# An adapter layer and an fp8 layer on eight cores: bias and x rows of the outputs are added up at another time and place

## The diff under test

`res` gets a set of places for the first pass: 104 and 108 KiB (the second buffer of rounded x, last read in chunk 5), 196 (B's low part) and 192 (B's high part, read last by the candidate's products). SyncE loads bias into the first three once chunk 5 is done, and into the fourth once the row of W and B has landed; GpSimd adds the x rows accordingly. `cand_w` and `cand_h` get other places, and the candidate's products are written over `cand_x`, not into `cand_terms`.

```diff
-    cand_h = at("cand_h", 96, [P, D], f32)
-    cand_terms = at("cand_terms", 100, [P, D + ROWS], f32)
-    cand_w = at("cand_w", 104.5, [P, D + ROWS], f32)
+    cand_h = at("cand_h", 180, [P, D], f32)
+    cand_w = at("cand_w", 96, [P, D + ROWS], f32)
...
-    res = [at(f"res_{j}", kib, [P, D], f32) for j, kib in enumerate((144, 156, 192, 196))]
+    res = [[at(f"res_{run}_{j}", kib, [P, D], f32) for j, kib in enumerate(places)]
+           for run, places in enumerate(((104, 108, 196, 192), (144, 156, 192, 196)))]
...
-            def bias_and_out(run):
-
-                sp.wait_ge(scales_ready, 2 * run + 2)
-                for j in range(PER_CHUNK):
-                    sp.dma_start(res[j][:, :], bias).then_inc(res_landed[j], 16)
+            def load_bias(run, j):
+                sp.dma_start(res[run][j][:, :], bias).then_inc(res_landed[j], 16)
+
+            def outputs_stored(run):
+
                 if run:
+                    sp.wait_ge(scales_ready, 2 * run + 2)
+                    for j in range(PER_CHUNK):
+                        load_bias(run, j)
...
-            bias_and_out(0)
+            sp.wait_ge(h_ready, PER_CHUNK * (OWN - 1))
+            sp.wait_ge(squared, 2 * (OWN - 1))
+            for j in range(PER_CHUNK - 1):
+                load_bias(0, j)
+
+            sp.wait_ge(cand_h_done, len(CAND_PARTS))
+            sp.wait_ge(cand_w_landed, 16)
+            load_bias(0, PER_CHUNK - 1)
+            outputs_stored(0)
...
+            def add_x_rows(j):
+                row = own_rows[Q_ORDER[j]]
+                pool.wait_ge(res_landed[j], 16)
+                nc.gpsimd.dma_start(res[0][j][:, :], x_rows[row:row + SEQ, :],
+                                    accum_op=ALU.add).then_inc(res_ready[j], 16)
+
+            for j in range(PER_CHUNK - 1):
+                add_x_rows(j)
             pool.wait_ge(h_ready, PER_CHUNK * OWN)
...
-            for j in range(PER_CHUNK):
-                row = own_rows[Q_ORDER[j]]
-                pool.wait_ge(res_landed[j], 16)
-                nc.gpsimd.dma_start(res[j][:, :], x_rows[row:row + SEQ, :],
-                                    accum_op=ALU.add).then_inc(res_ready[j], 16)
+            add_x_rows(PER_CHUNK - 1)
...
-                summed = nc.vector.scalar_tensor_tensor(cand_terms[:, part], cand_x[:, part], 1.0, cand_w[:, part],
+                summed = nc.vector.scalar_tensor_tensor(cand_x[:, part], cand_x[:, part], 1.0, cand_w[:, part],
```

More of the change, by code:

```diff
@@ L416, in bias_and_out @@
                         sp.wait_ge(out_ready, outputs * run + 2 * j + n + 1)
-                        sp.dma_start(out[tok(Q_ORDER[j]), part], res[j][:, part]).then_inc(stored, 16)
-            bias_and_out(0)
+                        sp.dma_start(out[tok(Q_ORDER[j]), part], res[run][j][:, part]).then_inc(stored, 16)
+            sp.wait_ge(h_ready, PER_CHUNK * (OWN - 1))
[6 more added lines that the diff above has]
+            outputs_stored(0)
             sp.wait_ge(again_ready, 1)
@@ L431, in _ @@
                     sp.dma_start(cand_x[:, 0:D], x_rows[r * SEQ:(r + 1) * SEQ, :]).then_inc(every_landed, 16)
-                bias_and_out(1)
+                outputs_stored(1)
                 sp.wait_ge(stored, 2 * 16 * outputs)
@@ L1429, in outputs_of @@
                         dve.wait_ge(own_landed_again[Q_ORDER[j]], 16)
-                        then(nc.vector.tensor_tensor(res[j][:, :], res[j][:, :], h_own[:, Q_ORDER[j], :], ALU.add))
+                        then(nc.vector.tensor_tensor(res[1][j][:, :], res[1][j][:, :], h_own[:, Q_ORDER[j], :], ALU.add))
                     for n, part, ps in out_parts(j):
                         dve.wait_ge(out_done, outputs * run + 2 * j + n + 1)
-                        nc.vector.scalar_tensor_tensor(res[j][:, part], ps, rescale[:, 0:1], res[j][:, part],
+                        nc.vector.scalar_tensor_tensor(res[run][j][:, part], ps, rescale[:, 0:1], res[run][j][:, part],
                                                        ALU.mult, ALU.add).then_inc(out_ready, 1)
```

## What the kernel has to compute

```python
H = einsum('btd,od->bto', x, W)
delta = einsum('btr,bor->bto', einsum('btd,brd->btr', x, A[idx]), B[idx]) * s[idx]
h = H + delta
amax_x, amax_w = max(abs(h)), max(abs(weight))
x_scale, w_scale = amax_x / 358.4, maximum(amax_x, amax_w) / 358.4
ffn = einsum('bsd,od->bso', q_dq(h, x_scale), q_dq(weight, w_scale)) + bias   # q_dq: to fp8 e4m3 and back
return x + ffn
```

## Where the time went without the edit

| | |
|---|---|
| time, median of 3 runs | 222.78 us (222.64 to 223.13) |
| the profiled execution | 222.4 us, slowest core's span 220.1 us |
| spans of the cores | 218.6 to 220.1 us |
| granted clock of TensorE | 0.992 to 0.998 of full |
| PE, DVE, ACT, POOL busy | 203.1, 145.1, 110.1, 67.1 us |
| `res<-in_bias`, 4 of 512 KB | 7.3 us from issue to landing (median) |
| `res<-in_x_rows`, 4 of 512 KB | 8.8 us |
| `out<-res`, 7 of 256 KB | 5.2 us |

### Its profile

One profiled execution on the slowest core, in us unless ns is written; L12 is line 12 of the kernel. 1 busy time (PEld: TensorE's weight loads), 2 busy tenths in 40 slices (PEclk: granted clock), 3 DMA queues, 4 the chain that ended last, 5 costly groups with the idle time before them and its releaser, 6 DMA issues.

```text
span 220.1 us, 2652 instructions; the slowest of 8 cores (218.6 to 220.1 us)
## 1 busy us (share of the span) xinstructions
PE 203.1 (92%) x992; PEld 121.0 (55%) x992; DVE 145.1 (66%) x223; ACT 110.1 (50%) x114; POOL 67.1 (31%) x43
## 2 busy tenths in 40 slices
PE   0299998999999999999999999999999999999990
PEld 0278775644444444444444444478777888874550
DVE  0266597736684583597492785988995436699870
ACT  2366564567596558586575618721500230098510
POOL 0299998022553253253262010030001001005000
PEclk9999999999999999999999999999999999999998
DMA  5999999408999998148057000030000202159996
GB/s 64 309 316 317 337 354 267 156 2 246 317 304 290 317 314 287 39 135 269 28 170 234 24 24 3 0 95 0 3 0 6 91 3 51 56 195 246 212 264 239
DMA packets 11264, 36.24 MB, mean 165 GB/s; under 512 B 1392, under 2 KB 1904, under 8 KB 11248
## 3 DMA queue, kind: packets, MB, share of 16 engines
q1 hardware_dynamic: 9360, 30.19, 43.6%
q0 software_dynamic: 1600, 5.31, 9.9%
q10 hardware_dynamic: 288, 0.52, 1.2%
HBM read 33.66 MB, written 2.36 MB: 164 GB/s over the span
## 4 chain that ended last, share of the span: by engine, by line
PE 70%; DMA 16%; DVE 6%; SPq 3%; issue 1%; ACT 1%; POOL 0%; POOLq 0%
PE h_ps L567 38%; DMA w_land<-in_W 8%; PE h_ps L731 7%; PE h_ps L569 7%; PE side L546 5%; DMA res<-in_x_rows 5%; DMA res<-in_bias 4%; PE side L551 2%; PE h_ps L812 2%; SPq L372 2%; PE h_ps L586 1%; DVE w_lo L1169 1%; DVE tok_max L1146 1%; SPq L368 1%; PE h_ps L608 1%
## 5 line engine op out<-in xcount | busy, mean ns | idle before, releaser
L567 PE MATMUL h_ps<-w,x 128*128 128x512 f16 x384 | 86.8, 379 | 0.3 <-DVE tok_max L1146 0.3
L567 PEld LDWEIGHTS h_ps<-w,x 128*128 128x128 f16 x384 | 37.0, 98 | 45.7 <-issue 1.1
L1146 DVE TENSOR_REDUCE tok_max<-h_ps 128x1 f32<-128x1024 f32 x29 | 34.8, 1220 | 25.8 <-PE h_ps L586 20.3
L569 PE MATMUL h_ps<-w_hi,x_hi 128*128 128x512 f32 x112 | 29.6, 409 | 9.4 <-ACT w_hi L935 9.4
L916 ACT ACTIVATE sq<-x 128x2048 bf16<-128x2048 f16 x12 | 22.9, 1906 | 21.8 <-DVE sq_sum L1152 21.8
L569 PEld LDWEIGHTS h_ps<-w_hi,x_hi 128*128 128x128 f32 x112 | 21.5, 196 | 14.8 <-DVE x_hi L1217 9.4
L444 POOL TENSOR_SCALAR w<-w_land 128x1024 f16<-128x1024 f32 x8 | 25.4, 3196 | 8.9 <-DMA w_land<-in_W 8.9
L908 ACT ACTIVATE x<-x_land 128x1024 f16<-128x1024 f32 x24 | 24.0, 1047 | 4.1 <-DMA x_land<-in_x_t 4.1
L466 POOL DMA_INDIRECT b_packed<-b_rows,packed_rows x10 | 10.4, 1045 | 48.8 <-PE h_ps L586 42.0
L1151 DVE TENSOR_TENSOR sq<-sq 128x1024 bf16<-128x1024 bf16 x16 | 17.2, 1076 | 5.3 <-ACT sq L916 5.3
L476 POOL TENSOR_TENSOR w_sq_sum<-w_sq_sum,w_sq 128x1152 bf16<-128x1152 bf16 x7 | 16.6, 2374 | 0.5 <-ACT w_sq L922 0.4
(11 more groups left out here) (204 smaller groups left out, 257.1 us busy)
## 6 DMA issues: line engine op xcount, KB each, us to landing
x_land<-in_x_t SPq DMA_DIRECT2D x31, 512.0 KB, 7.6
weight_f<-in_weight SPq DMA_DIRECT2D x8, 512.0 KB, 15.6
w_land<-in_W SPq DMA_DIRECT2D x7, 512.0 KB, 13.7
res<-in_bias SPq DMA_DIRECT2D x4, 512.0 KB, 7.3
res<-in_x_rows POOLq DMA_DIRECT2D x4, 512.0 KB, 8.8
out<-res SPq DMA_DIRECT2D x7, 256.0 KB, 5.2
a_land<-in_A SPq DMA_DIRECT2D x1, 512.0 KB, 17.4
b_land<-in_B SPq DMA_DIRECT2D x1, 512.0 KB, 19.0
```

What stands on the lines that cost most here:

```text
L567: nc.tensor.matmul(ps[:, hs], x_16[:, c % 2, k, tok(j)], w_16[:, k, hs], start=k == 0, stop=False)
L569: nc.tensor.matmul(ps[:, hs], x_hi[:, k, tok(j)], w_hi[:, k, hs], start=k == 0, stop=False)
L1146: nc.vector.tensor_reduce(tok_max[:, n:n + 1], h, AX.X, ALU.max, apply_absolute_value=True).then_inc(screened, 1)
```

## Timing with the edit

The kernel needs nearly the same time, 0.41% less.

| | before | after |
|---|---|---|
| time, median | 222.86 us | 221.92 us |
| ratio of the two | | 0.9959, 95% interval 0.9945 to 0.9974 |
| the profiled execution's slowest core | 220.1 us (core 3) | 220.0 us (core 5) |
| PE's last product on that core ends | 214.56 us | 214.74 us |
| stores' time from issue to landing there, median | 5.1 us | 2.9 us |

The kernel became faster by 0.4%, some 0.9 us. The two profiled executions end almost alike: PE's first product starts between 7.7 and 9.7 us into a core's span, differently from core to core and from one execution to the next, and PE's last product ends between 212.7 and 215.3 us. So the ends are compared from PE's last product on.

A forecast was written before the change was run, and what follows sets the result against it. The prediction took PE to bound the kernel up to the last outputs. At the end, 0.04 us from VectorE's wait and 1.2 us from earlier stores summed to about 1.25 us, giving 221.5 us, within 221.0 to 222.5.

The forecast's parts named there:

- The sum: At the kernel's end: 0.04 us from the wait plus 1.2 us from the stores, about 1.25 us, giving 221.5 us.
- The size: At the end: the last 128 KB moves by about 216.9 instead of 218.1 us, some 1.2 us earlier.
- The bound: Up to the last outputs the kernel is bound by PE, whose order the change leaves alone.
- VectorE's wait for x rows of the last sequence is worth 0.04 us: At the end: VectorE waits 1.48 us, but its last step starts just after PE ends; removal frees about 0.04 us.
- The stores find empty queues, which is the larger part: Behind 209 us: with x rows moved early, stores no longer share queues and end some 1.2 us earlier.
- Cores that don't wait for x rows have the same crowded end: At the end: cores without the wait for x rows were taken to have equally crowded queues; no separate size.
- Three bias loads and three adds in chunk 6 cost nothing: Between about 127 and 143 us: 3 MB moved off the path; nothing changes if the queue clears by the gather.
- The estimate of 12 us: In chunk 6: the three bias loads and three adds, 3 MB at 246 GB/s, take 12 us.
- The way to 223.8 us: Chunk 7: adds overrun, gather lands some 5 us late, about 1.5 us reaches the end; slower by over 0.2%: 0.07.

## Review

### Why the prediction came out as it did

*The sum (221.5 us, 1.25 us faster).* The kernel took 221.92 us against 222.86, 0.94 us faster: inside the range of 221.0 to 222.5, and short of the sum by a quarter. That it came so near is partly luck: one term was too small and something that the sum lacked took most of the difference back (under *The size*).

*The bound.* The forecast had PE bound the kernel up to its last product, unchanged by the change. That held: PE's last product ended at 214.56 us on the slowest core before and at 214.74 after, on other cores between 212.7 and 215.3.

*VectorE's wait for x rows of the last sequence is worth 0.04 us.* The forecast gave this wait almost nothing, although VectorE stood 1.48 us in it. This was right in substance. The wait went away on the four cores that had it, and on one of them VectorE's last step had started 1.3 us behind PE because of it. Yet a kernel with four bias loads and four adds put back late, into places that nobody reads, took 221.94 us when VectorE waited for them and 222.14 us when it didn't. The kernels have a block under `If(repeat == 1)` behind the outputs that does everything over and is branched over with these inputs; with it left out of both, they took 221.12 and 221.15 us. Taken away alone the wait gives nothing, since the results are then stored into queues that the same adds still hold.

*The stores find empty queues, which is the larger part.* Right, and the main cause as far as it was shown. In the kernel before, the adds of x rows took 104.6% of the queues between 208 and 212 us on the slowest core and the stores 0.2%; after, the adds are gone from there and the stores' median time to landing on the slowest core fell from 5.1 to 2.9 us. With the block left out, the changed kernel took 0.9850 of the original time, and 0.9947 once four bias loads and four adds were put back late with nobody waiting: 2.1 us for their being in the queues, with about 0.8 us either way. With the block in place the same step was from 0.9959 to 0.9981, about 0.5 us of the 0.9, and there the intervals overlap. In both steps the two kernels were not run side by side, but each against the original kernel. So the late transfers' cost is shown clearly only without the block. That all transfers share 16 engines whichever engine issues them is also what the Trainium skill says (DMA: Bandwidth & Descriptors, Issuing engines are not separate DMA queues); the trace agrees, as from 209 to 213 us the adds took 82.1% of the queues' time and the stores 21.4%, together slightly more than the whole as the profile counts it.

*The size, 1.2 us.* This is the step that missed. The forecast took the stores to be over when the queues' mean share fell, at about 218.1 us before the change and 216.9 after it, as if a store had only its own bytes to wait for. Instead, the last store of the slowest core landed at 219.7 us before and at 219.6 after, and the time from PE's last product to the end fell from 5.5 to 5.0 us as a mean of the cores. Something else held the end. In the changed kernel, on six of eight cores one of the last two stores took 1.0 to 2.4 us to be issued, against 0.33 us for most others, and the slowest store of each core took 3.3 to 4.7 us to land. Leaving out the block that is branched over took that away (no issue above 0.35 us, the slowest stores 2.6 to 3.5 us): the time from PE's last product to the end became 3.0 to 3.1 us on every core, and the changed kernel took 219.80 us, 2.1 us less. In the kernel before, the slowest cores of the profiled execution without the block were still those with late adds, and leaving it out saved only 0.6 us. Without the block the change was worth 2.47 us (222.27 against 219.80). So the forecast's 1.2 us was about half of what the change is worth when nothing else holds the end, and the block, which the sum left out, hid 1.5 us of that.

*Cores that don't wait for x rows have the same crowded end.* This was wrong. Before the change the four cores without the wait had queues busy to only 0.30 to 0.51 between 215 and 217 us, against 1.07 on the slowest core, and their stores landed in 3.0 to 3.4 us (median). Still their ends came 5.2 to 5.6 us behind PE's last product, as on the crowded cores: the second thing that held the end could be seen there before the change.

The Trainium skill (Runtime: NRT & Kernel Launch, Instruction fetch mechanics) says that instructions are fetched by transfers in blocks of 16 KiB and that a branch taken out of the window forces one. The trace agrees so far that packets of 16 KB and 8 KB on queues named for instructions lie between 214 and 217 us on the slowest core of the changed kernel, and that without the block no core had any between 210 us and the end of its span.

*Three bias loads and three adds in chunk 6 cost nothing.* This held: the adds were issued from 131.8 to 137.1 us, ScalarE waited 3.40 us for chunk 7's rows of B against 3.23 before, and PE stayed busy. The estimate of 12 us for them was too short, however. The loads were issued from 127.3 us on and the queues were busy to 0.89 between 140 and 144 us, so that they took about 17 us. They cleared just before the gather was issued at 144.40 us. The way to 223.8 us, a gather 5 us late, did not come, but there was little room left.

*What stays open.* The kernels with the old transfers at the old time were still 0.2 to 0.3% faster than the kernel before, the one with VectorE's waits included (0.4 to 0.6 us; the intervals with the block, 0.9960 to 0.9997 and 0.9964 to 0.9998, end close to 1). They differ from it in the last output's place and operand, in one idle place, in the early transfers of three sequences, and, like the changed kernel, in the places of the candidate's rows and products. Which of these does it wasn't tried, so that about half of the 0.9 us has no shown cause.

### What to carry to other kernels

Look for loads that run late in the stretch in which the outputs are stored. Here they cost the same whether or not an engine waited for them, so that removing the wait alone gave nothing, and moving the transfers to an idle stretch did. Adds that ended early in the storing cost nothing: three of 512 KB, over by about 210 us, left the time where it was. Before crediting the whole gap behind the last product to a crowded queue, look at the cores whose queue isn't crowded: if their gap is as long, something else ends there, such as the fetches of a block that is branched over. A mean share of the queues doesn't tell when the last store lands; its issue and landing do.

### What the runs showed of the hardware

- Transfers that add, issued by GpSimd, kept SyncE's stores out almost entirely while they ran: in 4 us on the slowest core 219 packets of the one and 1 of the other, though five stores had been issued by then; in a kernel where nobody waited for the adds, 218 and 5. The Trainium skill (DMA: Bandwidth & Descriptors, Queues, rings and completion order) has each engine take turns between its queues, a whole packet of about 9 to 17 descriptors at a time. If each packet of the profile's rows is one such descriptor, 219 on 16 engines are an estimated 14 for each, one or two turns; so these rows neither show the turns nor speak against them.
- While the adds ran, the queues counted as full moved some 208 GB/s (0.83 MB in 4 us); stores, with the queues as full, some 400 GB/s (0.80 MB from 215 to 217 us).
- A block of instructions that is never executed cost the changed kernel 2.1 us at its end.
